# Attention in an eight-layer kernel: scores in column groups, padded stacks, two groups' products in one bank

### Which function is being tuned?

```python
scores = q_embed @ k_embed.T / D ** 0.5      # layer 3: polar embedding, 16 wide
out = softmax(scores) @ v
scores = -(|q|^2 - 2 q @ q.T + |q|^2.T) / sqrt(dk)   # layer 5: distances, never positive
context = softmax(scores) @ q
scores = q @ k.T / sqrt(D) + G               # layer 7: G is a Gaussian gate over key positions
ctx = softmax(scores) @ v
```

### What was edited?

- Each 128x512 score matmul becomes four of 32 stationary columns, written to partitions 0, 32, 64 and 96 of the same bank. The separate tiles for the maximum keep their 128 columns.
- The stack of layer 5 grows from 54 to 66 rows, the new ones zero in the keys.
- `VW` goes from 16 to 32: the values of even groups lie in columns 0 to 8, those of odd groups in 16 to 24, the others are zero, and two groups accumulate in one bank. The bank is copied, transposed and normalised once for two groups.
- With a maximum, ScalarE copies the turned context from PSUM to SBUF, DVE inverts its sums, and Pool multiplies (in its order ahead of the splitting of the maximum). Without one, DVE inverts and multiplies from PSUM as before.
- The waits on ring banks count by who frees them, and the next phases take the ring's banks by their last uses.

```diff
...
 class AttentionBuffers:
 
 
-    VW = 16
+    VW = 2 * 16
     SLOTS = NG
     PROBS = 3
     ROWS = 64 + GATE_FIRST + 3 * DH + 2
...
         self.v_ones = [sb(f"v_ones{u}", [P, NT, GH, self.VW]) for u in range(2)]
         self.probs = [sb(f"probs{c}", [P, GH, T]) for c in range(self.PROBS)]
         self.ctxT = [sb(f"ctxT{u}", [P, T]) for u in range(2)]
-        self.inv = [sb(f"inv{u}", [P, NT, GH]) for u in range(2)]
+        self.raw_ctx = [sb(f"raw_ctx{u}", [P, NT, GH, 2, DH + 1]) for u in range(2)]
+        self.inv = [sb(f"inv{u}", [P, NT, GH, 2]) for u in range(2)]
         self.prepared = nc.alloc_semaphore(f"{tag}_prepared")
 
     def set_up(self, pool):
...
         self.PER = GH // self.WIDE
         self.UNITS = self.PER * NT
         self.max_at = 64 + first
-        self.rows = self.max_at + 2 if self.with_max else rows
+        self.PAD = 0 if self.with_max else 12
+        self.rows = self.max_at + 2 if self.with_max else rows + self.PAD
         self.scores, self.pv_place, self.ring = places
         self.PAIRS, self.BANKS = len(self.scores), len(self.ring)
         self.ps_s = [psum[:, i:i + self.WIDE, :] for i in self.scores]
...
                     uses += [("tile", s, 4 * c + i) for i in range(4)]
                 if self.with_max and c == 0 and 1 <= s <= self.N:
                     uses.append(("max", s - 1))
-                if c == 2 and s - self.LAG >= 1:
+                if c == 2 and s - self.LAG >= 1 and (s - self.LAG) % 2 == 0:
                     uses.append(("ctx", s - self.LAG - 1))
         uses.append(("ctx", self.N - 1))
         self.nth = {use: r for r, use in enumerate(uses)}
+        self.last_uses = uses[-self.BANKS:]
+        self.by_act = {use for use in uses if self.with_max and use[0] == "ctx"}
+        self.freed, count = {}, 0
+        for use in uses:
+            count += use not in self.by_act
+            self.freed[use] = count
+        self.uses = uses
 
     def ring_place(self, use):
         return self.ring[self.nth[use] % self.BANKS]
 
+    def bank_used(self, eng, r):
+        use = self.uses[r]
+        if use in self.by_act:
+            eng.wait_ge(self.ctx_copied, use[1] // 2 + 1)
+        else:
+            eng.wait_ge(self.bank_free, self.freed[use])
+
     def bank_done(self, eng, place):
 
         if place in self.ring:
-            last = max(r for r in self.nth.values() if self.ring[r % self.BANKS] == place)
-            eng.wait_ge(self.bank_free, last + 1)
+            self.bank_used(eng, max(r for r in self.nth.values() if self.ring[r % self.BANKS] == place))
         elif place == self.pv_place:
-            eng.wait_ge(self.ctxT_ready, self.N)
+            eng.wait_ge(self.ctxT_ready, self.N // 2)
         else:
             eng.wait_ge(self.exp_done, self.UNITS * self.N)
 
     def context_done(self, eng, b):
 
-        eng.wait_ge(self.bank_free, self.nth["ctx", NG * b + NG - 1] + 1)
+        eng.wait_ge(self.ctx_scaled, NG // 2 * (b + 1))
 
     def stacks_done(self, eng):
         eng.wait_ge(self.scores_done, self.UNITS * self.N)
...
         wait_ge(pool, self.pv_done, NT * (n - 1))
         if self.before is not None:
             self.before.values_ready(pool, b)
-        pool.tensor_copy(self.buf.v_ones[n % 2][:, :, :, 0:DH],
+        pool.tensor_copy(self.buf.v_ones[n % 2][:, :, :, 16 * (n % 2):16 * (n % 2) + DH],
                          self.sv.vtok[:, tiles_of(b), g * GW:(g + 1) * GW].rearrange("p t (h d) -> p t h d", h=GH)).then_inc(self.v_copied, 1)
 
     def split_max(self, pool, n):
-        pool.wait_ge(self.bank_free, self.nth["tile", n, self.TILES - 1] + 1)
+        pool.wait_ge(self.bank_free, self.freed["tile", n, self.TILES - 1])
         if n > 0:
             pool.wait_ge(self.bank_full, self.nth["max", n - 1] + 1)
         pool.tensor_copy(self.max_parts[:, 0, :], self.minus_max[n % 2][:, :]).then_inc(self.hi_ready, 1)
...
     def gpsimd(self, pool, s):
         if s >= self.LAG:
             self.copy_v(pool, s - self.LAG)
+        if self.with_max and s - self.LAG >= 1 and (s - self.LAG) % 2 == 0:
+            self.scale(pool, s - self.LAG - 1)
         if self.with_max and s < self.N:
             self.split_max(pool, s)
 
+    def gpsimd_end(self, pool):
+        self.scale(pool, self.N - 1)
+
     def bank(self, pe, use):
         r = self.nth[use]
-        wait_ge(pe, self.bank_free, r - self.BANKS + 1)
+        if r >= self.BANKS:
+            self.bank_used(pe, r - self.BANKS)
         if r < self.BANKS and self.before is not None:
             self.before.bank_done(pe, self.ring[r])
         return self.ps_r[r % self.BANKS]
...
         g = m % self.buf.SLOTS
         for j in range(self.WIDE):
             h = self.WIDE * part + j
-            last = pe.matmul(self.ps_s[i % self.PAIRS][:, j, :], self.buf.k_stack[g][0:self.rows, h, c * P:(c + 1) * P],
-                             self.buf.q_stack[g][0:self.rows, h, :], start=True, stop=True)
+            for r in range(0, P, 32):
+                last = pe.matmul(self.ps_s[i % self.PAIRS][r:r + 32, j, :], self.buf.k_stack[g][0:self.rows, h, c * P + r:c * P + r + 32],
+                                 self.buf.q_stack[g][0:self.rows, h, :], start=True, stop=True)
         last.then_inc(self.scores_done, 1)
 
     def tile(self, pe, n, i):
...
         pe.wait_ge(self.exp_done, self.UNITS * m + self.PER * (c + 1))
         if c == 0:
             pe.wait_ge(self.v_copied, m + 1)
-            wait_ge(pe, self.ctxT_ready, m)
+            wait_ge(pe, self.ctxT_ready, m // 2)
             if m == 0:
                 pe.wait_ge(self.bank_zeroed, 1)
         for h in range(GH):
             last = pe.matmul(self.ps_pv[32 * h:32 * h + self.buf.VW, :], self.buf.v_ones[m % 2][:, c, h, :],
-                             self.buf.probs[(NT * m + c) % self.buf.PROBS][:, h, :], start=(c == 0), stop=(c == NT - 1))
+                             self.buf.probs[(NT * m + c) % self.buf.PROBS][:, h, :], start=(c == 0 and m % 2 == 0), stop=(c == NT - 1 and m % 2 == 1))
         last.then_inc(self.pv_done, 1)
 
     def turn_ctx(self, pe, m):
-        pe.wait_ge(self.ctxT_ready, m + 1)
+        pe.wait_ge(self.ctxT_ready, m // 2 + 1)
         to = self.bank(pe, ("ctx", m))
         for t in range(NT):
-            last = pe.transpose(to[:, t * P:(t + 1) * P], self.buf.ctxT[m % 2][:, t * P:(t + 1) * P], self.sv.ident[:, :])
+            last = pe.transpose(to[:, t * P:(t + 1) * P], self.buf.ctxT[m // 2 % 2][:, t * P:(t + 1) * P], self.sv.ident[:, :])
         last.then_inc(self.bank_full, 1)
 
     def turn_max(self, pe, n):
...
                 self.pv(pe, m, c - 1)
             elif c == 0 and m >= 1:
                 self.pv(pe, m - 1, NT - 1)
-            if c == 2 and m >= 1:
+            if c == 2 and m >= 1 and m % 2 == 0:
                 self.turn_ctx(pe, m - 1)
 
     def tensor_end(self, pe):
...
 
     def evacuate(self, eng, m):
         eng.wait_ge(self.pv_done, NT * m + NT)
-        if m >= 2:
-            eng.wait_ge(self.bank_full, self.nth["ctx", m - 2] + 1)
+        if m >= 4:
+            eng.wait_ge(self.bank_full, self.nth["ctx", m - 4] + 1)
         if self.with_max:
-            copied = eng.activation(self.buf.ctxT[m % 2][:, :], self.ps_pv[:, :], ACT.Copy)
+            copied = eng.activation(self.buf.ctxT[m // 2 % 2][:, :], self.ps_pv[:, :], ACT.Copy)
         else:
-            copied = eng.tensor_copy(self.buf.ctxT[m % 2][:, :], self.ps_pv[:, :])
+            copied = eng.tensor_copy(self.buf.ctxT[m // 2 % 2][:, :], self.ps_pv[:, :])
         copied.then_inc(self.ctxT_ready, 1)
 
     def scalar(self, act, m):
...
                 wait_ge(act, self.pv_done, NT * m + c - self.buf.PROBS + 1)
             act.activation(self.buf.probs[(NT * m + c) % self.buf.PROBS][:, self.WIDE * part:self.WIDE * (part + 1), :],
                            self.ps_s[i % self.PAIRS], ACT.Exp).then_inc(self.exp_done, 1)
-            if self.with_max and v == self.PER and m >= 1:
+            if self.with_max and v == self.PER and m >= 1 and m % 2 == 0:
                 self.evacuate(act, m - 1)
+            if self.with_max and v == 3 * self.PER - 1 and m >= 1 and m % 2 == 0:
+                self.copy_ctx(act, m - 1)
 
     def scalar_end(self, act):
         if self.with_max:
             self.evacuate(act, self.N - 1)
+            self.copy_ctx(act, self.N - 1)
+
+    def copy_ctx(self, act, m):
+        r = self.nth["ctx", m]
+        act.wait_ge(self.bank_full, r + 1)
+        wait_ge(act, self.ctx_scaled, m // 2 - 1)
+        act.activation(self.buf.raw_ctx[m // 2 % 2][:, :, :, :, :].rearrange("p t h u c -> p (t h) u c"),
+                       self.ps_r[r % self.BANKS][:, :].rearrange("p (a u c) -> p a u c", a=NT * GH, u=2)[:, :, :, 0:DH + 1],
+                       ACT.Copy).then_inc(self.ctx_copied, 1)
 
     def fill_keys(self, dve):
         buf = self.buf
...
                 dve.memset(buf.k_stack[u][32:64, :, :].bitcast(F32), 0.0)
```

(65 more changed lines are left out.)

### What does the profiler show before the change?

The page is one execution under the profiler, slowest core; times in us unless marked ns, Lnnn a source line. Parts: engine busy times, 40 slices in busy tenths (PEclk is TensorE's granted clock), DMA queues, the critical chain, the costliest instruction groups (busy, mean ns, idle before and its releaser), DMA issues. The chain is left out here.

```text
span 1957.0 us, 30448 instructions
## 1 busy us (share of the span) xinstructions
PE 1703.2 (87%) x10142; PEld 725.4 (37%) x10142; DVE 1265.4 (65%) x2594; ACT 1319.0 (67%) x2222; POOL 347.9 (18%) x634
## 2 busy tenths in 40 slices
PE   7899976745999999978699999777764999999988
PEld 4666655620222222257222222245430222222256
DVE  4777786887999999745201111135556999999833
ACT  5555543971778777756459999656652878778863
POOL 4324223421000000033100000023321000000143
PEclk9998986975999999989759999889875999999999
DMA  4000000144222222100211111001233112212101
GB/s 116 1 1 1 1 1 1 49 148 127 67 75 75 67 73 75 37 1 25 80 38 53 50 50 50 8 17 56 73 91 90 53 53 58 60 53 55 38 7 38
DMA packets 114591, 98.49 MB, mean 50 GB/s; under 512 B 25866, under 2 KB 104516, under 8 KB 114436
## 3 DMA queue, kind: packets, MB, share of 16 engines
q1 hardware_dynamic: 112636, 95.61, 17.2%
q10 hardware_dynamic: 1800, 0.92, 0.2%
HBM read 64.34 MB, written 32.11 MB: 49 GB/s over the span
## 5 line engine op out<-in xcount | busy, mean ns | idle before, releaser
L1547 ACT ACTIVATE m_probs<-m_psum 128x512 f32<-128x512 f32 (+1 forms) x768 | 525.5, 740 | 167.1 <-PE m_psum L1455 156.8
L1547 ACT ACTIVATE e_probs<-e_psum 128x512 f32<-128x512 f32 x512 | 277.6, 599 | 93.6 <-PE e_psum L1455 84.4
L1587 DVE TENSOR_REDUCE a_minus_max<-e_psum 128x1 f32<-128x512 f32 x512 | 317.3, 683 | 24.6 <-PE e_psum L1464 24.5
L1587 DVE TENSOR_REDUCE a_minus_max<-m_psum 128x1 f32<-128x512 f32 x512 | 317.3, 683 | 23.7 <-PE m_psum L1464 23.6
L1455 PE MATMUL m_psum<-m_q_stack,m_k_stack 114*128 114x512 bf16 (+1 forms) x1024 | 301.6, 398 | 10.4 <-DMA m_k_stack<-n_parts 8.3
L1475 PE MATMUL m_psum<-m_probs,m_v_ones 128*16 128x512 f32 x2048 | 283.4, 622 | 1.4 <-ACT m_probs L1547 1.2
L1455 PEld LDWEIGHTS m_psum<-m_q_stack,m_k_stack 114*128 114x128 bf16 (+1 forms) x1024 | 72.7, 98 | 258.1 <-ACT m_probs L1547 150.3
L1455 PE MATMUL e_psum<-e_q_stack,e_k_stack 126*128 126x512 bf16 x512 | 156.0, 387 | 2.1 <-ACT e_probs L1547 2.1
L1475 PE MATMUL e_psum<-e_probs,e_v_ones 128*16 128x512 f32 x1024 | 136.6, 597 | 0.9 <-POOL e_v_ones L1421 0.7
L1428 POOL CAST a_max_parts<-a_minus_max 128x16 bf16<-128x16 f32 x64 | 12.7, 198 | 681.4 <-DVE a_minus_max L1587 681.4
L1464 PE MATMUL m_psum<-m_k_stack,m_q_stack 48*128 48x512 bf16 x512 | 100.1, 401 | 35.3 <-DMA m_k_stack<-polar_k 34.7
(11 more groups left out here) (392 smaller groups left out, 2809.7 us busy)
## 6 DMA issues: line engine op xcount, KB each, us to landing
polar_q<-d_p_q_parts SPq DMA_DIRECT2D x24, 256.0 KB, 3.1
polar_k<-d_p_k_parts SPq DMA_DIRECT2D x24, 256.0 KB, 3.2
m_q_stack<-polar_q SPq DMA_DIRECT2D x64, 96.0 KB
m_q_stack<-dist_parts SPq DMA_DIRECT2D x192, 32.0 KB
m_k_stack<-dist_parts SPq DMA_DIRECT2D x192, 32.0 KB
gate_parts<-d_p_curve_parts SPq DMA_DIRECT2D x24, 256.0 KB, 3.0
m_k_stack<-polar_k SPq DMA_DIRECT2D x62, 96.0 KB
e_q_stack<-gate_parts SPq DMA_DIRECT2D x64, 72.0 KB
```

The lines of the kernel that those rows point to most:

```text
L1547: act.activation(self.buf.probs[(NT * m + c) % self.buf.PROBS][:, self.WIDE * part:self.WIDE * (part + 1), :], self.ps_s[i % self.PAIRS], ...
L1587: dve.tensor_reduce(self.minus_max[n % 2][:, k:k + 1], ps[:, :], AX.X, ALU.max, negate=True).then_inc(self.bank_free, 1)
```

### How fast was the old version?

| | us |
|---|---|
| median of 3 runs | 1962.37 |
| lowest, highest | 1939.16, 1966.72 |
| the profiled execution: its time, its span | 1958.81, 1957.0 |
| busy in the span: PE, DVE, ACT, POOL | 1703.2 (87%), 1265.4 (65%), 1319.0 (67%), 347.9 (18%) |
| mean granted clock of TensorE | 0.912 of full speed |

### What was predicted before the run?

It took ScalarE to bound layer 5, and DVE and TensorE, waiting for each other, layers 3 and 7. Savings of 24 and 26 us gave 1962 - 50 = 1912 us, range 1875 to 1948.

### Faster or slower?

Change in run time: -2.8%.

The kernel takes 1902.79 us (median of 4 runs, 1901.28 to 1906.04), against 1961.91 us before (4 runs); the ratio is 0.9723 (by the means of the runs; their medians give 0.970), with a 95% interval of 0.9647 to 0.98. The profiled execution took 1903.42 us with a span of 1901.6 us, 55.4 less than before's 1957.0. The kernel before varies from 1939 to 1967 us from run to run. Ratios leave out executions that took over 1.5% longer than the quickest of the same kernel.

What follows compares the result with a forecast made beforehand.

Steps and rivals of the forecast that it cites:

- The changeovers cost 0.10 + 0.13 us for each key tile: All three attentions, TensorE: switching between 128-column and 32-column work costs 0.23 us, four times per group of heads, and should go.
- Four matmuls of 32 columns cost one of 128: Scores on TensorE: four 32-column matmuls were expected to cost the same as one 128-column matmul.
- The danger named as the strongest: Score tiles: fourfold instructions bind, 0.27 us for 0.213, adding some 90 us, about 2000 us; chance of slower 0.09.
- Layer 5 falls from 8.65 to 7.9 us a group: Second attention, no maximum: TensorE loses 0.9 us a group, ScalarE becomes the limit at about 7.9; 32 x 0.75 = 24 us.
- Layers 3 and 7 fall from 11.3 to 10.9 us: The two attentions with a maximum: groups end near 10.9 us, from 11.3, saving 64 x 0.4 = 26 us.
- The late maximum: Layers 3 and 7: Pool scales before splitting the maximum, so every second group TensorE stalls 0.6 to 0.8 us.
- the 10.6: Layers 3 and 7: group time in us before the stall, with DVE near 10.35 and TensorE about 10.1.
- that mutual wait: Layers 3 and 7: DVE and TensorE wait for each other through four banks, lifting DVE's 10.35 us to 10.6.
- Set-up adds memsets, worth little: Set-up: a few memsets and Pool work at the ends, claimed to be worth little, no size given.

### Why was the prediction nearly right in its time, and where its sum was wrong?

The main cause of the gain is that TensorE no longer changes between 128-column scores and 32-column products. Put alone on the kernel before, scores in 32-column groups over stacks of 66 rows or more took 1907.8 us, 0.9779 (0.975 to 0.9808) of the time of the kernel before, by the 13 executions of it made beside them (median 1950.0 us), and the groups of layers 3 and 7 took 11.05 us, those of layer 5 7.91. The whole change took 1902.8 us, 0.9723 of the kernel before by four executions (median 1961.9 us), with groups of 11.10 and 7.64 us. With everything else changed and the scores back at 128 columns, the groups of layers 3 and 7 took 11.41 us, no less than the 11.38 of before, and those of layer 5 took 8.11, for 8.39 before and 7.64 with the full change. With the column groups and all else changed, but layer 5's stack at 54 rows, its groups took 8.17. The Trainium skill has the rule in TensorEngine Tiling (Array Packing), section Tiling Modes, Key Properties: "Changing tiling mode (not just tile) drains the TensorE". The traces agree, in that the steps are longer where the shapes differ, and give the price: 0.09 us into the product and 0.13 us out of it in layer 3.

- **The changeovers cost 0.10 + 0.13 us for each key tile, and both go.** Right. Scores to product went from 0.53 to 0.44 us, product to scores from 0.99 to 0.86.
- **Four matmuls of 32 columns cost one of 128.** Right: two score tiles take 0.60 us in four pieces each and in one. The danger named as the strongest, 0.27 us for 0.213 and a time of 2000 us, did not come.
- **Layer 5 falls from 8.65 to 7.9 us a group, limited by ScalarE, 24 us in all.** Right in its limit, and right in size by luck, as both levels were 0.26 too high: at full clock it was 8.39 before (the 8.65 held part of the slow stretch at its start) and is 7.64; 32 x 0.75 = 24. The forecast took the 7.75 us that ScalarE was busy in a group before (143.4 us for 148 exponentials) for what its exponentials need, but the new group is shorter than that: with few waits between them they keep ScalarE busy for 7.39 us (156.1 for 169). ScalarE waits 5 us of 160. Of the 0.75, some 0.48 is the column groups (7.91 with them alone) and 0.27 the halved copies and transposes.
- **Layers 3 and 7 fall from 11.3 to 10.9 us, 26 us in all.** This term was too large: 11.38 to 11.10, and 20 us over both layers. The late maximum was sized well (TensorE stands 0.64 us every second group, for 0.6 to 0.8; with Pool splitting the maximum ahead of its scaling, and nothing else altered, the kernel took 1891.1 us and a group takes 0.30 us less, that is 0.61 for two). What failed is the 10.6 that it was added to: without the stand the groups take 10.80. The 10.6 was DVE's work, put at 10.35, and 0.25 for the waits of DVE and TensorE for each other. With Pool's order turned DVE has only 10.15 us of work in a group but waits 0.65 for TensorE's tiles (6.0 us of 100); in the changed kernel it waits 1.02 (9.2 of 100), where it was 0.75 before (9.9 of 150). So the mis-sized term is that mutual wait. One reading, which no run isolates, is that TensorE's transposes of the context still hold back the maximum's tiles once in two groups; before, DVE filled that time with its reciprocal (0.26 us) and multiply (0.29), and now it waits, for 0.76 us in both orders of Pool. The timeline of the changed kernel at that place, with DVE's wait in brackets:

```profile
650.55 2.48 DVE L1624 TENSOR_REDUCE a_minus_max<-m_psum 128x1 f32<-128x512 f32 x4 [0.76 <-PE m_psum L1487]
```

- **Set-up adds memsets, worth little.** Wrong: DVE's memsets of layer 5's keys take 13.8 us for 4.1, and the way from layer 3 to layer 5 grew by 12.0 us. With 54 rows and one memset a stack, all else changed, it was 8.7 us shorter, and with the column groups and the padding alone on the kernel before it was 9.8 us longer than before, so most of it is theirs.
- **Not in the sum at all: the clock at the start of layer 5.** There the kernel before ran its first four groups in 57.7 us for 31.7 after, with the granted clock at 0.50 (1.2 GHz) until 1019 us. That is 26 us, 23 beyond what the steady groups gain.

That the forecast of 1912 us lies only 9 us off the 1902.8 is in part luck, as its errors cancel: in the pair of profiles +23 us at layer 5's start, -12 us on the way to it, -6 us in layers 3 and 7.

What holds the clock down is only bounded by the runs. In the three profiled kernels with a changeover in layer 5 (128 columns and 54 rows, 128 columns and 66 rows, 32 columns and 54 rows) its first four groups took 57.7, 49.2 and 49.1 us; in the three without one (with the column groups alone, with the full change, and with Pool's order turned) 32.1, 31.7 and 31.3. So neither the rows nor the columns do it by themselves; in these six profiles it goes with the changeover. But the changeover alone is not enough either: the kernel before has it in layers 3 and 7 too, and there the clock was at full speed 6.4 and 4.7 us after the first exponential, and in layer 5 it stayed at full speed from 1019 us to the layer's end with every changeover still made. What sets the start of layer 5 apart stays open, and it rests on one profile of each kernel.

### What carries over to other kernels?

When TensorE looks fully busy but alternates between matmuls of different shapes, measure from start to start across the change, and give the scores the product's column count by splitting each matmul in four, and enough rows by padding with zeros: here that was worth 2.2% (1.9 to 2.5%), nearly half of it through the clock at the start of one layer. When work is moved to an idle engine, look at what it stands ahead of there; in layers 3 and 7 0.8 us of scaling in front of a 0.4 us split undid the whole benefit of halving it. Padding is not free either: twelve rows of zeros cost 9 to 10 us here, through eight more memsets in series.

### What did the runs show of the hardware that was not expected?

- The changeover depends on rows and columns both: products of 128 rows and 32 columns next to scores of 54 rows and 32 columns stepped 0.99 and 0.98 us; next to 66 rows and 32 columns 0.92 and 0.87; next to 66 rows and 128 columns 0.96 and 1.00. Stacks of 114 rows (layer 3) and 126 rows (layer 7) with 32 columns step 0.44 and 0.86 us for two score tiles, for 0.53 to 0.54 and 0.98 with 128 columns; so 66, 114 and 126 rows behave here as the product's 128 do, and 54 do not. Where between 54 and 66 the line lies, no run shows.
- TensorE can be busy in every stretch of 10 us and yet be granted 1.2 GHz for 49 us on end (970 to 1019 us in the kernel before). A busy share alone does not show it; the granted clock and the exponentials per stretch (6 for 11) do.
- A DVE memset of 2 partitions takes the same 0.91 us as one of 32, and the context's multiply of 128x128 elements takes Pool 0.40 us (from SBUF) for DVE's 0.29 (from PSUM).
- A busy time taken where an engine waits between its instructions is not the least that they need: ScalarE's exponentials of 128x1024 took 0.97 us of busy time each in layer 5 before (143.4 for 148) and 0.92 after (156.1 for 169).
